# Sparse graph attention on eight cores: own rows of x loaded once and transposed on TensorE, interleaved rows, the bk term as columns of Wq, eight kept neighbours, new instruction orders

### Which function is being tuned?

```python
# n = 4096 rows of x (width 256), adj 4096 x 4096 int32, ones with probability 0.000488281
mask = adj.astype(jnp.float32) + jnp.eye(n, dtype=jnp.float32)
q = (h @ Wq.T + bq).reshape(n, N_HEADS, D_K)          # 8 heads of 32
k = (h @ Wk.T + bk).reshape(n, N_HEADS, D_K)
v = (h @ Wv.T + bv).reshape(n, N_HEADS, D_K)
scores = jnp.einsum('nhd,mhd->hnm', q, k) / jnp.sqrt(jnp.float32(D_K))
scores = jnp.where(mask[None, :, :] == 0, jnp.float32(-1000000000.0), scores)
attn = jax.nn.softmax(scores, axis=-1)
ctx = jnp.einsum('hnm,mhd->nhd', attn, v).reshape(n, D_MODEL)
attn_out = ctx @ Wo.T + bo
h1 = _layer_norm(h + attn_out, ln1_g, ln1_b)
ff = jax.nn.relu(h1 @ W1.T + b1) @ W2.T + b2          # hidden width 1024
h2 = _layer_norm(h1 + ff, ln2_g, ln2_b)
```

### What does the change do?

- Layout of rows: tile t held rows 128t to 128t+127; now partition p of tile t holds row 4p+t, in adj, x and the output.
- The transposed copy of the core's rows (xT, 512 KB) is no longer loaded. The rows themselves are loaded once, in xT's stead and ahead of Wqkv, and eight transposes on TensorE with two copies on ScalarE make xT.
- The bk term: Wq times bk, summed by head, is put once as eight columns ahead of Wq (and bq times bk likewise into the bias), so that q's matmul (264 columns) gives the eight terms too. The steps `q_bk` and `bk_score` of every tile go.
- Of up to 16 neighbours found, eight and the first are kept instead of fifteen and the first (REST falls from 14 to 7); the second ranking in `rest_keys` goes, and a check for rows with more than nine is added to the flag.
- `ff2` becomes two steps of half the length, and all engines get new orders, with 7 instead of 15 `keep` steps.

```diff
-REST = SLOTS - 2
+REST = FOUND - 1
+SCORED = 1 + NEAR + REST
...
 TENSOR_STEPS = steps("""
-    qk_over:0 tail_over:0 keep:0 keep:0 keep:0
-    keep:0 keep:0 keep:0 prefix:0 own_kv:0 list:0 own_q:0 turn:0.0 own_kv:1 own_q:1 own_kv:2 turn:0.1 keep:0 keep:0 keep:0 keep:0 prefix:1
-    own_q:2 own_kv:3 turn:1.0 spread_T:0 list:1 own_q:3 qx:0 near_k:0.0 turn:0.2 keep:0 rest_kv:0 spread_T:1 near_k:0.1
-    turn:1.1 near_v:0.0 turn:1.2 keep:0 near_v:0.1 back:0 near_k:1.0 mxe:0 rest_kv:1 qx:1 ctx:0 prefix:2 near_v:1.0
-    near_v:1.1 near_k:1.1 turn:2.0 list:2 keep:0 keep:0 ctxT:0 turn:3.0 near_k:2.0 turn:2.1 back:1 wo:0 near_k:2.1 turn:2.2 mxe:1
-    keep:0 spread_T:2 rest_kv:2 prefix:3 qx:2 near_v:2.0 list:3 turn:3.1 near_v:2.1 qx:3 ctx:1 h1T:0 spread_T:3 near_k:3.0
-    ff1:0.0 back:2 ctxT:1 near_k:3.1 turn:3.2 mxe:2 wo:1 ff1:0.1 rest_kv:3 ctx:2 ff2:0 ctxT:2 h1T:1 near_v:3.0 back:3
-    wo:2 mxe:3 ff1:1.0 ff1:1.1 near_v:3.1 h1T:2 ctx:3 ff2:1 ctxT:3 ff1:2.0 wo:3 ff1:2.1 h1T:3 flags:0 ff2:2 ff1:3.0
-    ff1:3.1 ff2:3
+    qk_over:0 tail_over:0 x_T:0 x_T:1 keep:0 prefix:0 own_kv:0 keep:0 list:0 own_q:0 own_kv:1 own_q:1 keep:0 turn:0.0
+    own_kv:2 own_q:2 own_kv:3 keep:0 turn:0.1 prefix:1 own_q:3 keep:0 turn:1.0 list:1 spread_T:0 near_k:0.0 near_k:0.1
+    near_v:0.0 qx:0 turn:0.2 rest_kv:0 spread_T:1 near_k:1.0 near_v:0.1 turn:1.1 keep:0 turn:1.2 back:0 mxe:0
+    near_k:1.1 rest_kv:1 prefix:2 qx:1 near_v:1.0 list:2 turn:2.0 ctx:0 keep:0 near_v:1.1 ctxT:0 turn:3.0 near_k:2.0
+    turn:2.1 back:1 wo:0 turn:2.2 spread_T:2 near_k:2.1 mxe:1 rest_kv:2 prefix:3 qx:2 near_v:2.0 near_v:2.1 turn:3.1
+    qx:3 ctx:1 h1T:0 spread_T:3 list:3 near_k:3.0 ff1:0.0 ctxT:1 near_k:3.1 back:2 ff2:0.0 wo:1 turn:3.2 mxe:2 ff1:0.1
+    rest_kv:3 ctx:2 near_v:3.0 ff2:0.1 ctxT:2 h1T:1 near_v:3.1 back:3 wo:2 mxe:3 ff1:1.0 ff1:1.1 ctx:3 ff2:1.0 h1T:2
+    ctxT:3 ff2:1.1 wo:3 ff1:2.0 ff1:2.1 ff2:2.0 h1T:3 flags:0 ff2:2.1 ff1:3.0 ff1:3.1 ff2:3.0 ff2:3.1
 """)
...
 VECTOR_STEPS = steps("""
-    find:0.0 find:0.1 near_key:0 rest_keys:0 pairs:0 find:1.0 index:0 find:1.1 near_key:1 rest_keys:1 find:2.0 pairs:1
-    bk_score:0 find:2.1 near_key:2 index:1 rest_keys:2 find:3.0 near_prod:0 rest_score:0 place:0 near_score:0 max:0
-    less:0 bk_score:1 less_rest:0 weigh_near:0 weigh_rest:0 find:3.1 ctxn:0 pairs:2 near_prod:1 index:2 rest_score:1
-    place:1 near_score:1 max:1 less:1 near_key:3 bk_score:2 rest_keys:3 less_rest:1 weigh_near:1 pairs:3 norm1:0
-    bk_score:3 weigh_rest:1 nh:0 near_prod:2 index:3 rest_score:2 place:2 ctxn:1 near_score:2 max:2 less:2 less_rest:2
-    near_prod:3 weigh_near:2 norm1:1 weigh_rest:2 near_score:3 nh:1 rest_score:3 place:3 ctxn:2 norm2:0 max:3 norm1:2
-    less:3 less_rest:3 nh:2 weigh_rest:3 weigh_near:3 ctxn:3 norm2:1 flags:0 norm1:3 nh:3 flags2:0 norm2:2 norm2:3
+    find:0.0 bq_bk:0 find:0.1 near_key:0 rest_keys:0 pairs:0 wq_bk:0 find:1.0 index:0 find:1.1 near_key:1 rest_keys:1
+    find:2.0 pairs:1 find:2.1 index:1 near_prod:0 near_score:0 near_key:2 find:3.0 rest_score:0 place:0 rest_keys:2
+    max:0 less:0 find:3.1 less_rest:0 weigh_near:0 pairs:2 weigh_rest:0 index:2 ctxn:0 near_prod:1 rest_score:1
+    place:1 near_score:1 max:1 less:1 near_key:3 less_rest:1 rest_keys:3 weigh_near:1 norm1:0 pairs:3 weigh_rest:1
+    nh:0 near_prod:2 rest_score:2 ctxn:1 index:3 place:2 near_score:2 hits:0 max:2 less:2 near_prod:3 norm1:1
+    less_rest:2 weigh_rest:2 weigh_near:2 near_score:3 ctxn:2 rest_score:3 nh:1 place:3 max:3 less:3 less_rest:3
+    norm1:2 weigh_rest:3 weigh_near:3 norm2:0 nh:2 ctxn:3 norm1:3 norm2:1 nh:3 flags:0 norm2:2 flags2:0 norm2:3
     norm2b:3
 """)
...
 LOADS = steps("""
-    adj:0.0 adj:0.1 wqkv:0 xT:0 adj:1.0 adj:1.1 adj:2.0 adj:2.1 wo:0 x_own:0 adj:3.0 adj:3.1 w1:0 w2:0
+    adj:0.0 adj:0.1 x_own:0 wqkv:0 adj:1.0 adj:1.1 adj:2.0 adj:2.1 wo:0 adj:3.0 adj:3.1 w1:0 w2:0
 """)
...
-        wqkv = sb("wqkv", [P, KD, 3 * D])
+        wqkv = sb("wqkv", [P, KD, H + 3 * D])
...
-        best = sb("best", [P, T, SLOTS])
-        rest_k = sb("rest_k", [P, SLOTS - 1])
+        best = sb("best", [P, T, FOUND])
...
+        wq_bk = piece(KD * D).rearrange("p (k d) -> p k d", k=KD)
+        bq_bk = piece(D)
...
-        own_q_p = [bank[6][:, 0:D], bank[6][:, D:2 * D]]
+        own_q_p = bank[6][:, 0:QW]
...
+        adj_t = [adj.rearrange("(p t) n -> t p n", t=T)[t] for t in range(T)]
+        out_t = [out.rearrange("(p t) d -> t p d", t=T)[t] for t in range(T)]
...
-                sp.dma_start(adjb[:, i * UW:i * UW + HALF], adj[t * P:(t + 1) * P, b * HALF:(b + 1) * HALF]).then_inc(adj_in[i], 16)
+                sp.dma_start(adjb[:, i * UW:i * UW + HALF], adj_t[t][:, b * HALF:(b + 1) * HALF]).then_inc(adj_in[i], 16)
 
             def load_wqkv(_):
-                sp.dma_start(wqkv[:, :, :], wqkvT).then_inc(wqkv_in, 16)
-
-            def load_xT(_):
-                sp.dma_start(xTs[:, :, :], xT).then_inc(xT_in, 16)
+                sp.dma_start(wqkv[:, :, H:H + 3 * D], wqkvT).then_inc(wqkv_in, 16)
 
             def load_wo(_):
                 sp.dma_start(wo[:, :, :], woT).then_inc(wo_in, 16)
 
             def load_x_own(_):
-                sp.dma_start(xr[:, :, :], x_own.rearrange("(t p) d -> p t d", p=P)).then_inc(xr_in, 16)
+                sp.dma_start(xr[:, :, :], x_own.rearrange("(p t) d -> p t d", t=T)).then_inc(xr_in, 16)
...
+            def bias_product(_):
+                pool.wait_ge(qk_ready, 1)
+                nc.gpsimd.tensor_tensor(bq_bk[:, :], qk_b[:, H:QW], qk_b[:, QW:QW + D], ALU.mult).then_inc(col_prod, 1)
+
+            def weight_product(_):
+                pool.wait_ge(qk_ready, 1)
+                pool.wait_ge(wqkv_in, 16)
+                nc.gpsimd.tensor_tensor(wq_bk[:, :, :], wqkv[:, :, H:QW], qk_b[:, QW:QW + D].unsqueeze(1).to_broadcast([P, KD, D]), ALU.mult).then_inc(col_prod, 1)
+
             def q_add(t):
 
                 pool.wait_ge(own_read, t + 1)
-                pool.wait_ge(qk_ready, 1)
-                nc.gpsimd.tensor_tensor(QB[:, t, 0:D], QB[:, t, 0:D], qk_b[:, 0:D], ALU.add).then_inc(q_added, 1)
-
-            def q_times_bk(t):
-
-                pool.wait_ge(q_added, t + 1)
-                if t > 0:
-                    pool.wait_ge(q_ready, t)
-                nc.gpsimd.tensor_tensor(qbk[:, :], QB[:, t, 0:D], qk_b[:, D:2 * D], ALU.mult).then_inc(qbk_ready, 1)
+                pool.wait_ge(col_ready, 1)
+                nc.gpsimd.tensor_tensor(QB[:, t, :], QB[:, t, :], qk_b[:, 0:QW], ALU.add).then_inc(q_added, 1)
...
+            def x_T(i):
+                act.wait_ge(x_turned, i + 1)
+                nc.scalar.copy(xTs[:, :, :].rearrange("p k (t n) -> p t k n", t=T)[:, 2 * i:2 * i + 2, :, :],
+                               ring_p[i].rearrange("p (t k n) -> p t k n", t=2, k=KD)).then_inc(xT_ready, 1)
...
-                nc.scalar.copy(QB[:, t, 0:D], own_q_p[t % 2])
+                nc.scalar.copy(QB[:, t, :], own_q_p)
...
-            def bk_score(t):
-
-                dve.wait_ge(qbk_ready, t + 1)
-                nc.vector.tensor_reduce(QB[:, t, D:QW], heads(qbk[:, :]), AX, ALU.add).then_inc(q_ready, 1)
+            def bias_column(_):
+                dve.wait_ge(col_prod, 1)
+                nc.vector.tensor_reduce(qk_b[:, 0:H], heads(bq_bk[:, :]), AX, ALU.add).then_inc(col_ready, 1)
+
+            def weight_column(_):
+                dve.wait_ge(col_prod, 2)
+                nc.vector.tensor_reduce(wqkv[:, :, 0:H], wq_bk[:, :, :].rearrange("p k (h d) -> p k h d", h=H), AX, ALU.add).then_inc(col_ready, 1)
...
-                apart(dve)
-                st.mark(nc.vector.match_replace(rest_k[:, :], best[:, t, 0:FOUND], found_p[:, 1:SLOTS], 0.0))
-                st.wait()
-                apart(dve)
-                st.mark(nc.vector.max(best[:, t, FOUND:SLOTS], rest_k[:, :]))
-                st.wait()
...
+            def x_T(i):
+
+                pe.wait_ge(tail_ready, 3)
+                pe.wait_ge(pool_const, 7)
+                pe.wait_ge(xr_in, 16)
+                for t in range(2):
+                    for k in range(KD):
+                        at = (t * KD + k) * P
+                        ins = nc.tensor.transpose(ring_p[i][:, at:at + P], xr[:, 2 * i + t, k * P:(k + 1) * P], ident[:, :])
+                ins.then_inc(x_turned, 1)
...
             def own_q(t):
-                pe.wait_ge(qk_ready, 1)
+                pe.wait_ge(col_ready, 2)
                 pe.wait_ge(tail_ready, 3)
-                pe.wait_ge(xT_in, 16)
+                pe.wait_ge(xT_ready, t // 2 + 1)
                 if t >= 1:
                     pe.wait_ge(own_read, t)
                 for k in range(KD):
-                    ins = nc.tensor.matmul(own_q_p[t % 2], xTs[:, k, t * P:(t + 1) * P], wqkv[:, k, 0:D], start=(k == 0), stop=(k == KD - 1))
+                    ins = nc.tensor.matmul(own_q_p, xTs[:, k, t * P:(t + 1) * P], wqkv[:, k, 0:QW], start=(k == 0), stop=(k == KD - 1))
                 ins.then_inc(own_done, 1)
...
-            def ff2(v):
```

(88 more changed lines are left out.)

58 lines of the change are left out of this document (28 added, 30 removed).

### What does the profiler show before the change?

How to read it: one execution, slowest core, us unless ns; L and a number is a source line. 1 busy time by engine, 2 the same in 40 slices (tenths; PEclk the granted TensorE clock), 3 DMA queues, 4 the chain that set the end, 5 groups by cost and what they waited for, 6 DMA issues and landing times.

```text
span 115.0 us, 1630 instructions; the slowest of 8 cores (110.6 to 115.0 us)
## 1 busy us (share of the span) xinstructions
PE 94.2 (82%) x442; PEld 69.7 (61%) x442; DVE 70.0 (61%) x217; ACT 52.6 (46%) x135; POOL 47.4 (41%) x69
## 2 busy tenths in 40 slices
PE   0709999997979645999959999999999998999600
PEld 0104276655646325868835767968898896899400
DVE  2007584976998079498988999886672454140240
ACT  3212210581342214490563544976777976617310
POOL 4000403093722905269609917757036802920500
PEclk9999999999999997699999999999999999999996
DMA  2999999999999940894021001000000000020020
GB/s 43 291 208 280 310 322 339 338 352 292 239 249 273 275 162 9 296 348 177 0 46 51 6 3 46 0 0 0 0 6 0 0 0 0 0 95 2 6 94 9
DMA packets 3712, 14.85 MB, mean 129 GB/s; under 512 B 626, under 2 KB 1650, under 8 KB 2420
## 3 DMA queue, kind: packets, MB, share of 16 engines
q1 hardware_dynamic: 2976, 13.11, 35.7%
q0 software_dynamic: 576, 1.57, 6.6%
q10 hardware_dynamic: 148, 0.02, 0.2%
HBM read 14.17 MB, written 0.52 MB: 128 GB/s over the span
## 4 chain that ended last, share of the span: by engine, by line
PE 44%; DMA 26%; DVE 16%; issue 5%; SPq 3%; ACT 2%; POOL 0%; DVEq 0%; POOLq 0%
DMA adjb<-in_adj 17%; PE ps L1089 12%; PE ps L1076 11%; DMA work<-in_x,idx 9%; DVE raw L656 6%; PE ps L1022 5%; PE ps L1015 5%; PE ps L1005 3%; PE ps L1059 3%; PE ps L1046 2%; SPq L307 1%; PE ps L935 1%; DVE st L793 1%; PE ps L994 1%; SPq L313 1%
## 5 line engine op out<-in xcount | busy, mean ns | idle before, releaser
L656 DVE FIND_INDEX8 raw<-ones,adjb 128x8 uint32<-128x2056 int32 x8 | 18.3, 2294 | 0.0
L1076 PE MATMUL ps<-h1T,w 128*128 128x128 f32 x128 | 15.4, 276 | 0.0
L502 ACT ACTIVATE work<-adjb 128x2048 uint8<-128x2048 int32 x8 | 15.3, 1917 | 0.1
L1076 PEld LDWEIGHTS ps<-h1T,w 128*128 128x128 f32 x128 | 15.0, 192 | 0.3 <-ACT h1T L565 0.2
L388 POOL DMA_INDIRECT work<-in_x,raw x4 | 4.2, 1050 | 18.6 <-DVE raw L656 13.4
L530 ACT COPY work<-ps 128x256 f32<-128x256 f32 x12 | 4.5, 376 | 12.7 <-PE ps L994 12.7
L935 PE MATMUL ps<-qk_b,ident 128*128 128x256 f32 x30 | 9.7, 467 | 0.0
L1005 PE MATMUL ps<-wqkv,work 128*128 128x256 f32 x32 | 8.8, 400 | 0.7 <-ACT Vs L514 0.7
L994 PE MATMUL ps<-ident,work 128*128 128x128 f32 x24 | 4.8, 282 | 5.3 <-DMA work<-in_x,idx 3.4
L388 POOL DMA_INDIRECT work<-in_x,near_idx x4 | 4.1, 1016 | 12.2 <-DVE near_idx L676 8.8
L1015 PE MATMUL ps<-wqkv,work 128*128 128x256 f32 x32 | 9.0, 414 | 0.0
(11 more groups left out here) (138 smaller groups left out, 194.7 us busy)
## 6 DMA issues: line engine op xcount, KB each, us to landing
adjb<-in_adj SPq DMA_DIRECT2D x8, 1024.0 KB, 19.3
w<-in_w1T SPq DMA_DIRECT2D x1, 1024.0 KB, 6.4
w<-in_w2T SPq DMA_DIRECT2D x1, 1024.0 KB, 9.9
wqkv<-in_wqkvT SPq DMA_DIRECT2D x1, 768.0 KB, 13.1
xTs<-in_xT SPq DMA_DIRECT2D x1, 512.0 KB, 14.2
xr<-in_x_own SPq DMA_DIRECT2D x1, 512.0 KB, 27.9
out_rows<-ob SPq DMA_DIRECT2D x4, 128.0 KB, 2.3
wo<-in_woT SPq DMA_DIRECT2D x1, 256.0 KB
```

Source lines behind the costliest of these rows:

```text
L502: nc.scalar.activation(junk, adjb[:, i * UW:i * UW + HALF], ACT.Square, accum_out=sq[:, i:i + 1]).then_inc(squared, 1)
L656: nc.vector.max_index(raw[:, t, b * FOUND:(b + 1) * FOUND], ones8[:, :], adjb[:, i * UW:(i + 1) * UW]).then_inc(found, 1)
L1076: ins = nc.tensor.matmul(dst[:, j * P:(j + 1) * P], w1[:, k, c * P:(c + 1) * P], h1T[:, k, :], start=(k == 0), stop=(k == KD - 1))
```

### What were the times without the change?

| | before |
|---|---|
| median of 3 runs (lowest to highest) | 116.03 us (115.83 to 116.19) |
| profiled execution: own time | 116.72 us |
| profiled execution: span of the slowest core (all: 110.6 to 115.0) | 115.0 us |
| busy on that core: PE | 94.2 us (82%) |
| busy: VectorE (DVE) | 70.0 us (61%) |
| busy: ScalarE (ACT) | 52.6 us (46%) |
| busy: GpSimd (POOL) | 47.4 us (41%) |
| chain of waits, share of the span: PE / DMA / DVE | 44% / 26% / 16% |
| DMA of xT (512 KB): issue to landing | 14.2 us |
| DMA of Wqkv (768 KB): issue to landing | 13.1 us |

### Did it help?

Run time went down by 3.8%.

The changed kernel takes 111.69 us, the median of 4 runs (111.37 to 112.26), beside 116.11 us (115.83 to 116.82) for the kernel before: a ratio of 0.9616, 95% interval 0.9552 to 0.968, or 4.4 us less. The profiled execution took 112.26 us, with a span of 110.1 us on its slowest core, core 7 (all: 105.1 to 110.1).

What follows compares the result with a forecast made beforehand. Until about 36 us a chain through adj's load, VectorE's searches and tile 1's index was taken to bound, then TensorE. Gains of 2.2, 1.9 and 2.2 us made 6.3 at most; 3.8 counted gave 112.2 us, range 109.0 to 115.2.

Steps and rivals of the forecast that it cites:

- two main terms: Gather of tile 1's further neighbours starts about 2.2 us sooner; TensorE has 1.9 and 2.2 us less behind it.
- a little over half: Share of the 6.3 us at most that was counted, 3.8 us, for partly filled waits, competing early work and VectorE.
- Step 1: Ahead of tile 1's gather, VectorE loses pieces of 0.60, 0.41 and 1.18 us; the gather starts about 2.2 us sooner.
- Step 2: Early loads: the second adj tile still lands after 19.33 us of streaming, as x's rows replace xT; no gain.
- Step 3: VectorE ahead of tile 1's gather: the second ranking, from 27.60 to 28.20 us, goes and saves 0.60 us.
- Step 4: TensorE behind tile 1's gather: three fewer keep steps at 0.65 us each save 1.9 us.
- Step 5: TensorE: near products of two steps, 1.1 us each, move ahead of tile 1's gather and save 2.2 us behind it.
- The way to a slower kernel: Adj stream a quarter slower, 4.8 us, giving 117.0 us, or bk columns delaying VectorE's third search; slower overall had chance 0.09.

### Why was the prediction right, and which of its steps were not?

The forecast was 112.2 us and 87% for faster; measured were 111.69 us, 4.4 us less than before. Its two main terms, an earlier start of TensorE's last long stretch and less work in it, are what the traces show. Its sum of 6.3 us was cut to "a little over half", 3.8, without a count of its own, and the loads, put at nothing, are worth something. So how close the number came is in part luck.

**The main cause.** TensorE starts on tile 1's further neighbours 2.3 us sooner (43.2 to 41.0 us, means of the 8 cores), and from there to the last ff2 it is busy for 3.3 us less (57.2 to 53.9), while its idle time grew by 0.4 (2.2 to 2.5). So the last ff2 starts 5.2 us sooner, and the slowest core's span is 4.9 us shorter (115.0 to 110.1). The work that left the stretch is three keep steps of 0.44 us each and two near products of about 0.9 each, 3.1 us together. With all orders put back TensorE started at 42.5 us and was busy for 56.4, and 2.2 us of the 4.4 were gone: the orders carry about half of the gain, the contents of the steps the rest.

The change also moved the limit. Before, TensorE waited 0.5 us for VectorE in that stretch, now it waits 1.8 (means). Tile 0's scores came back at 45.0 us before and 41.4 now (medians), but before TensorE did not wait for them: a keep step and a near product stood ahead of them in its own list. So work put back on TensorE now falls into waits, and work put back on VectorE is paid in full. Undone one at a time the parts cost: sixteen neighbours kept 3.3 us, the bk term per tile 2.8 us, all orders 2.2 us, 512 KB of spare load ahead of the last adj tile 2.1 us. That is over 10 us, more than twice the gain. Each price holds with the others in place, is known to 1 to 1.5 us, and is no share of the gain.

**Step 1, the transpose of tile 1's further neighbours starts 2.2 us sooner:** right in size, 2.3 us in the mean and 2.5 in the median. What the start is worth is less clear. With tile 1's index alone put back behind tile 2's ranking the start moved by 0.8 us (median), the last ff2 with it by 0.7, and the time by 0.2 (ratio 0.9631 beside 0.9616, known to about 1 us). A second way ends at almost the same moment: tile 0's scores, which come from VectorE behind the search of tile 3. On core 3 the transpose started at 41.99 us and they came at 42.2.

**Step 2, the bytes ahead of the second adj tile are as many as before, so the loads give nothing:** the premise is true, the conclusion is the step that failed most. In place of two loads of 512 KB there is one, so everything behind the old place of the x rows lands sooner. VectorE waited 2.0 us (mean of the cores) for the last tile's adj before and 0.75 us now. With 512 KB loaded ahead of it again the kernel took 113.70 us beside 116.05 for the one before, a ratio of 0.980 in place of 0.962, so these bytes are worth 2.1 us. TensorE's wait for the gather of tile 1's further neighbours grew in that run too, from 0.8 to 2.4 us, so the load costs on two ways.

**Step 3, the shorter ranking is worth 0.60 us, one tile's:** mis-sized. With the ranking and all sixteen neighbours put back it cost 3.3 us. In the new order tile 2's ranking stands between tile 0's placing and its maxima; TensorE waited 0.7 to 2.5 us there, where it waits 0.6 without the ranking, and on one core its clock fell to half (1.2 GHz) behind the waits. The same holds for bk: priced at one reduction of 0.41 us, it cost 2.8 us. Its products sit in GpSimd's list and its reductions in VectorE's, and TensorE waited 0.7 us more for VectorE.

**Step 4, three keep steps fewer give 1.9 us:** too large, as one holds TensorE for 0.44 us and not for 0.65, and in the changed kernel they give nothing. With three put back the ratio was 0.9609 against 0.9616 and the stretch as long as without them: TensorE was busy for 1.2 us more and idle for 1.2 less. The forecast allowed for this only as a general discount. What they cost in the kernel before, where TensorE hardly waited for VectorE, was not run.

**Step 5, two near products pulled ahead give 2.2 us:** a fifth to half of it. Put back, they cost 0.4 us of time and 1.1 us of the stretch, for the same reason: behind the transpose they ran while TensorE would have waited (idle 1.6 us in place of 2.5).

**The way to a slower kernel,** adj rows four times as far apart streaming slower or the bk columns holding VectorE up: neither came. Adj took 19.2 us from issue to landing in the median, 19.3 before. VectorE waited 0.2 to 1.2 us for the product behind the columns, but its third search started at 19.8 us in the median of the cores, where adj had held it until 20.2 before.

**What the new order lost.** On six of eight cores TensorE waits 1.4 us for tile 1's placed scores, before the change on none. On core 3 of the changed kernel, VectorE, then GpSimd, then TensorE:

```profile
51.62 1.42 DVE L751 TENSOR_TENSOR placed<-work,scr 128x56 fp32r<-128x56 f32 x1
```

```profile
50.87 1.41 POOL L394 TENSOR_TENSOR work<-work,QB 128x256 f32<-128x256 f32 x2
52.24 0.71 POOL L438 TENSOR_TENSOR xr<-xr,tail_b 128x256 f32<-128x256 f32 x1
52.92 0.71 POOL L443 TENSOR_TENSOR tail_b<-tail_b 128x256 f32<-128x256 f32 x1
```

```profile
53.09 0.29 PE L1057 MATMUL ps<-placed,rows_of 128*128 128x56 f32 x1 [1.41 <-DVE placed L751]
```

The same operation lasts 0.22 us for tile 0, where GpSimd is idle. Here GpSimd's operations follow each other without a gap, and it ends 0.09 us after the third of those shown, as the fourth begins. The Trainium skill, page "SBUF — State Buffer", section "Who interferes with whom", says that a VectorE instruction with two inputs in SBUF contends with a GpSimd instruction that reads SBUF, and that the ports they share are an exclusive lock, where the order of issue decides who is blocked. The trace agrees in that the operation is held up, 1.42 us beside 0.22; why it got in at that moment and not behind an earlier GpSimd operation is not shown. Moving GpSimd's products was not tried, so what this wait costs in time is open.

**Still open:** how the orders' 2.2 us split over the engines. The two pieces tried, tile 1's index (0.2 us) and the near products (0.4 us), do not fill them, and with intervals of about 0.01 in the ratio a finer split was out of reach.

### What carries over to other kernels?

Where a nearly full engine is fed from the in-order list of another, price a step by what stands behind it in the feeder's list, not by its own length: a ranking of 0.60 us for each tile, counted for one of them, cost 3.3 us with the wider operations that go with it. After removing a load, look down the queue for every search, gather or step that waits for a later transfer, not only for the first. Ask which engine will be waited for after the change: where TensorE waits for VectorE anyway, filler matmuls cost nothing, so taking them out is no gain to count there.

### What did the runs show of the hardware?

TensorE's clock makes a short wait dearer than it is. In the changed kernel core 7 waited 2.51 us for the gather of tile 2's further neighbours. Its windows (busy us of PE, PEld, DVE, ACT and POOL; then the granted clock, the DMA share and GB/s):

```profile
52.00:54.00 2.00, 0.82 (x4) 0.38 (x2) 1.79 (x9) 0.00 (x0) 1.54 (x3) 1.00 0.50 201
54.00:56.00 2.00, 0.67 (x3) 0.67 (x4) 0.36 (x3) 0.00 (x0) 0.00 (x0) 0.81 0.02 8
56.00:58.00 2.00, 2.00 (x8) 1.64 (x7) 0.00 (x0) 1.94 (x4) 1.22 (x2) 0.50 0.01 4
58.00:60.00 2.00, 2.00 (x4) 0.85 (x5) 1.92 (x9) 0.61 (x2) 1.08 (x2) 0.84 0.26 66
```

Behind 2.5 us in which TensorE did nothing the granted clock went from 2.4 GHz (1.00) to 1.2 GHz (0.50) and back at 58 to 60 us; core 0, whose longest wait there was 0.7 us, kept 1.00. The length of one wait does not settle it: core 1 fell to 0.50 at 44 to 46 us behind waits of 1.0 and 0.6 us, while core 3 waited 1.5 and 0.6 us in the same place and kept 1.00. Core 7 ended at 110.1 us, core 0 at 105.2, with mean clocks of 0.968 and 0.991. The Trainium skill, page "TensorE: Matmul & The Clock Gate", section "Part 1: The HAM clock gate", names these two levels and makes recent activity what chooses between them; by that rule, the trace agrees. As the metric is the slowest core, one core's late gather can set it: core 7 needed 58.9 us for the stretch from that transpose of tile 1 to the last ff2, the five cores that kept 1.00 needed 55.3 to 55.8.
